# A per-image feed-forward with the weights standing in TensorE, and a weight split moved to a later stage

### What does this kernel compute?

```python
last = hidden_states[:, -1, :]
logits = gelu(last @ Wp1 + bp1) @ Wp2 + bp2
sel = argmax(softmax(logits))
h = gelu(einsum('bsh,bhf->bsf', hidden_states, W1[sel]) + b1[sel])   # 256 -> 512
reasoned = einsum('bsf,bfh->bsh', h, W2[sel]) + b2[sel]              # 512 -> 256
return hidden_states + 0.3 * (reasoned @ Wo + bo)
```

### Which lines change?

For each pair, both images' W1 and W2 are copied out of the experts' store. VectorE copies the first image's W1 and W2 (and the second image's W2 for pairs 0 and 1); ScalarE copies the second image's W1, and its W2 from pair 2 on. The copies land in the old buffers and in four that are free by then. The weights stand in TensorE, 32 columns at a time, and an image's 36 tokens are streamed; hidden features and result come out turned, so the transposes and the copies around them go. The second predictor's exponential becomes a tanh with arithmetic on VectorE. GpSimd waits for the last W2 product before it splits the second feed-forward's matrices; the three memsets stay behind the split in its order.

```diff
+COLUMNS = 32
+UP_SETS = 3
+W2_DVE = 2
...
+        def up_second(p):
+
+            return q[:, :, 0:FFN] if p % 2 else kqv[:, :, 0:FFN]
+
+        def down_second(p):
+
+            flat = hg.rearrange("p b n -> p (b n)") if p % 2 else sc.rearrange("p b n -> p (b n)")
+            return flat[:, 0:FC * EMB].rearrange("p (k n) -> p k n", k=FC)
...
             pool.wait_ge(S["kx_dve"], HALVES)
+            pool.memset(hgT.rearrange("p b k (i s) -> p (b k i) s", i=2)[:, :, SEQ:], 0.0)
             bias_step(3)
...
             pool.tensor_tensor(kv_lo, qkv[:, :, EMB:], kv_hi[:, :, :].bitcast(F32), ALU.subtract)\
                 .then_inc(S["kv_lo"], 1)
 
-            pool.wait_ge(S["pv_mm"], PAIRS)
+            pool.wait_ge(S["f2_mm"], PAIRS)
             pool.wait_ge(S["fw_in"], 32)
 
...
+            def second_matrix(p):
+
+                act.wait_ge(S["pick_ready"], p // HPAIRS + 1)
+                if p >= 2:
+
+                    act.wait_ge(S["f1_mm"], p - 1)
+                r = (2 * p + 1) % 8
+                second_expert[p] = act.value_load(pick[r:r + 1, p // HPAIRS, 0:1], min_val=0, max_val=EXP - 1)
+                act.activation(up_second(p), w1a[:, bass.ds(second_expert[p], 1), :, :], ACT.Copy)\
+                   .then_inc(S["w1_second"], 1)
+
             act.wait_ge(S["w1a_in"], 16)
-            e = act.value_load(pick[1:2, 0, 0:1], min_val=0, max_val=EXP - 1)
-            act.activation(w1s[:, 0, 1, :], w1a[:, bass.ds(e, 1), 1, :], ACT.Copy).then_inc(S["w1_second"], 1)
+            act.wait_ge(S["score_mm"], PAIRS)
+            second_matrix(0)
             square(1, 1)
             one_hot_columns(0)
+            second_matrix(1)
             inverse_root(1, 1)
             act.preload_act_table_set("gelu_and_others")
 
-            def second_matrix(p):
-
-                act.wait_ge(S["pick_ready"], p // HPAIRS + 1)
+            def down_matrix(p):
+
+                act.wait_ge(S["f2_mm"], p - 1)
+                act.activation(down_second(p), w2a[:, bass.ds(second_expert[p], 1), :, :], ACT.Copy)\
+                   .then_inc(S["w2_copied"], 1)
+
+            act.wait_ge(S["w2a_in"], 32)
...
+            def hidden_gelu(p):
+
+                act.wait_ge(S["f1_mm"], p + 1)
                 if p >= 2:
 
                     act.wait_ge(S["f2_mm"], p - 1)
...
+            for p in range(PAIRS):
+                hidden_gelu(p)
+                if p >= W2_DVE:
+                    down_matrix(p)
+                if p == 0:
+                    predictor_gelu(1)
                 if p == 1:
-                    predictor_gelu(1)
-                if 1 <= p <= PAIRS:
-                    second_matrix(p - 1)
-
+                    predictor_tanh(1)
                 if p == 2:
-                    act.preload_act_table_set("natural_log_exp_and_others")
-                    predictor_exp(1)
-                    act.preload_act_table_set("gelu_and_others")
+                    one_hot_columns(1)
+                if p + 2 < PAIRS:
+                    second_matrix(p + 2)
...
+                r = 2 * p % 8
                 e = dve.value_load(pick[r:r + 1, p // HPAIRS, 0:1], min_val=0, max_val=EXP - 1)
-                part = slice(0, 1 if p == 0 else CH)
-                dve.tensor_copy(w1s[:, p % 2, part, :], w1a[:, bass.ds(e, 1), part, :]).then_inc(S["w1_copied"], 1)
-
+                dve.tensor_copy(w1s[:, p % 2, :, :], w1a[:, bass.ds(e, 1), :, :]).then_inc(S["w1_copied"], 1)
+
+            def down_matrix(p, i):
+
+                if p >= 2:
+
+                    dve.wait_ge(S["f2_mm"], p - 1)
+                r = (2 * p + i) % 8
+                e = dve.value_load(pick[r:r + 1, p // HPAIRS, 0:1], min_val=0, max_val=EXP - 1)
+                dve.tensor_copy(down_second(p) if i else w2s[:, p % 2, :, :], w2a[:, bass.ds(e, 1), :, :])\
+                   .then_inc(S["w2_first"], 1)
+
+            one_hot(0)
             first_matrix(0)
-            one_hot(0)
             centre(1, 1, h)
-
-            for p in range(PAIRS + 4):
-                if p == 3:
-                    predictor_pick(1)
-                    one_hot(1)
-                if p + 1 < PAIRS:
-                    first_matrix(p + 1)
+            first_matrix(1)
+            dve.wait_ge(S["w2a_in"], 32)
+            down_matrix(0, 0)
+            down_matrix(0, 1)
+            scale(1, 1, xn)
+            first_matrix(2)
+            down_matrix(1, 0)
+            down_matrix(1, 1)
+            dve.wait_ge(S["bias_ready"], 1)
+            residual(0)
+            first_matrix(3)
+            predictor_logits(1)
+            predictor_pick(1)
+            one_hot(1)
+
+            def reasoned_rows(p):
+
+                dve.wait_ge(S["f2_mm"], p + 1)
+                dve.tensor_copy(rT[:, :, 2 * p * SEQ:2 * (p + 1) * SEQ],
+                                ps[:, 3 + p % 2, 0:CH * 2 * SEQ].rearrange("p (c n) -> p c n", c=CH))\
+                   .then_inc(S["r_ready"], 1)
+
+            for p in range(PAIRS):
+                reasoned_rows(p)
+                if p + 2 < PAIRS:
+                    down_matrix(p + 2, 0)
+                if p < HPAIRS:
+                    first_matrix(HPAIRS + p)
                 if p == 0:
...
+                    residual(1)
+                if p == HPAIRS - 1:
                     add_ffn(0)
-                if p == PAIRS:
+                if p == HPAIRS:
                     centre(2, 0, h)
...
+            def features_up(p):
+
+                if p >= UP_SETS:
+
+                    pe.wait_ge(S["f1_gelu"], p - UP_SETS + 1)
+                for i in range(2):
+                    pe.wait_ge(S["w1_second" if i else "w1_copied"], p + 1)
+                    w = up_second(p) if i else w1s[:, p % 2, :, :]
+                    toks = slice((2 * p + i) * SEQ, (2 * p + i + 1) * SEQ)
+                    for k in range(FC):
+                        o = 2 * SEQ * k + SEQ * i
+                        for c in range(CH):
+                            for at in range(0, 128, COLUMNS):
+                                pe.matmul(ps[at:at + COLUMNS, p % UP_SETS, o:o + SEQ],
+                                          w[:, c, 128 * k + at:128 * k + at + COLUMNS], xn[:, c, toks],
+                                          start=(i == 0 and k == 0 and c == 0), stop=False)
                 if p == 0:
                     pe.wait_ge(S["bias_ready"], 1)
                 pe.wait_ge(S["hot_columns"], p // HPAIRS + 1)
-                for i in range(2):
-                    last = pe.matmul(ps[64 * i:64 * i + 64, p % 2, :], hotT[:, 2 * p + i, :], bias_parts[:, 0:FFN],
-                                     start=False, stop=True)
+                for k in range(FC):
+                    o = 2 * SEQ * k
+                    last = pe.matmul(ps[:, p % UP_SETS, o:o + 2 * SEQ], bias_parts[:, 128 * k:128 * k + 128],
+                                     hotT[:, 2 * p:2 * p + 2, 0:SEQ], start=False, stop=(k == FC - 1))
                 last.then_inc(S["f1_mm"], 1)
 
-            def turn_rows(p):
+            def features_down(p):
                 pe.wait_ge(S["f1_gelu"], p + 1)
                 if p >= 2:
 
-                    pe.wait_ge(S["f1_T_ready"], p - 1)
-                for k in range(FC):
-                    part = slice(128 * k, 128 * k + 128)
-                    last = pe.transpose(ps[:, 2 + p % 2, part], hg[:, p % 2, part], ident)
-                last.then_inc(S["f1_t"], 1)
-
-            def rows_down(p):
-                pe.wait_ge(S["f1_T_ready"], p + 1)
-                pe.wait_ge(S["w2_copied"], p + 1)
-                if p >= 1:
-
-                    pe.wait_ge(S["f2_ready"], p)
+                    pe.wait_ge(S["r_ready"], p - 1)
+                for c in range(CH):
+                    o = 2 * SEQ * c
+                    pe.matmul(ps[:, 3 + p % 2, o:o + 2 * SEQ], bias_parts[:, FFN + 128 * c:FFN + 128 * c + 128],
+                              hotT[:, 2 * p:2 * p + 2, 0:SEQ], start=(c == 0), stop=False)
                 for i in range(2):
-                    pe.matmul(ps[64 * i:64 * i + 64, 4, 0:EMB], hotT[:, 2 * p + i, :], bias_parts[:, FFN:], start=True,
-                              stop=False)
-                for k in range(FC):
-                    for i in range(2):
-                        last = pe.matmul(ps[64 * i:64 * i + 64, 4, 0:EMB], hgT[:, p % 2, k, 64 * i:64 * i + 64],
-                                         down_weights(p, i, k), start=False, stop=(k == FC - 1))
+                    if p < W2_DVE:
+                        pe.wait_ge(S["w2_first"], 2 * p + i + 1)
+                    elif i == 0:
+                        pe.wait_ge(S["w2_first"], W2_DVE + p + 1)
+                    else:
+                        pe.wait_ge(S["w2_copied"], p - W2_DVE + 1)
+                    w = down_second(p) if i else w2s[:, p % 2, :, :]
+                    for c in range(CH):
+                        o = 2 * SEQ * c + SEQ * i
+                        for k in range(FC):
```

(153 more changed lines are left out.)

### What did one profiled run look like?

One profiled execution on the slowest core, in us unless ns is written; L12 is line 12 of the kernel. 1 busy time (PEld: TensorE's weight loads), 2 busy tenths in 40 slices (PEclk: granted clock), 3 DMA queues, 4 the chain that ended last, 5 costly groups with the idle time before them and its releaser, 6 DMA issues.

```text
span 313.3 us, 6605 instructions
## 1 busy us (share of the span) xinstructions
PE 285.1 (91%) x2341; PEld 229.6 (73%) x2341; DVE 201.2 (64%) x464; ACT 160.4 (51%) x314; POOL 123.2 (39%) x125
## 2 busy tenths in 40 slices
PE   8989999999998999979897999899987999999990
PEld 5968876773434455756566988899986999999890
DVE  0656776464587323989985797669485877644336
ACT  2646757565553453344515584656754675444400
POOL 7096575322892002000000069966796053223220
PEclk9999999999999999999999999999999999999997
DMA  7999300009999972800003000084228622211144
GB/s 234 411 439 429 144 3 3 2 8 325 291 159 180 178 108 71 355 6 0 0 3 142 2 0 2 0 319 168 81 66 284 230 67 85 88 50 37 41 141 130
DMA packets 24031, 41.39 MB, mean 132 GB/s; under 512 B 8032, under 2 KB 17864, under 8 KB 23488
## 3 DMA queue, kind: packets, MB, share of 16 engines
q1 hardware_dynamic: 15328, 34.11, 35.3%
q10 hardware_dynamic: 7024, 3.37, 5.7%
q0 software_dynamic: 1648, 3.50, 3.4%
HBM read 30.78 MB, written 10.19 MB: 131 GB/s over the span
## 4 chain that ended last, share of the span: by engine, by line
PE 68%; DVE 16%; ACT 8%; issue 5%; DMA 1%; DVEq 1%; ACTq 1%; SPq 0%
PE ps L1681 11%; PE ps L1683 10%; PE ps L1682 10%; PE ps L1661 4%; PE ps L1667 3%; PE ps L1883 3%; PE ps L1914 3%; PE ps L1756 3%; PE ps L1675 3%; PE ps L1770 3%; PE ps L1734 2%; PE ps L2280 2%; DVE acc L1646 2%; DMA X<-patches 1%; PE ps L1657 1%
## 5 line engine op out<-in xcount | busy, mean ns | idle before, releaser
L651 POOL TENSOR_TENSOR wslot<-wraw,wslot 128x352 fp32r<-128x352 f32 (+1 forms) x34 | 34.2, 1007 | 2.5
L693 POOL DMA_INDIRECT yd<-yrow,xrow x16 | 17.8, 1111 | 42.0 <-ACT yrow L1039 42.0
L667 POOL CAST rows<-cst 96x6 uint32<-96x6 f32 x2 | 0.3, 190 | 58.3 <-DVE xlo L1092 58.3
L898 ACT ACTIVATE wslot<-wraw 128x1408 fp32r<-128x1408 f32 (+1 forms) x19 | 21.2, 1121 | 1.9 <-issue 1.9
L1681 PE MATMUL ps<-wslot,xT_hi 128*128 x64 | 21.9, 343 | 0.0
L1683 PE MATMUL ps<-wslot,xT_hi 128*128 x64 | 20.6, 323 | 0.0
L1682 PE MATMUL ps<-wslot,xT_lo 128*128 x64 | 20.6, 323 | 0.0
L1883 PE MATMUL ps<-w1a,xn 128*64 x32 | 16.0, 607 | 0.5 <-issue 0.4
L1613 DVE TENSOR_TENSOR hp<-sil_t,ps 128x352 f32<-128x352 f32 x16 | 8.3, 520 | 12.4 <-PE ps L1683 8.6
L1883 PE MATMUL ps<-w1s,xn 128*64 128x512 f32 x32 | 15.6, 605 | 0.6 <-DVE w1s L1233 0.6
L707 ACT ACTIVATE sq<-xc 128x576 f32<-128x576 f32 x10 | 6.8, 682 | 17.7 <-DVE xc L1070 17.7
(11 more groups left out here) (295 smaller groups left out, 941.4 us busy)
## 6 DMA issues: line engine op xcount, KB each, us to landing
xd<-pad SPq DMA_DIRECT2D x1, 6144.0 KB, 43.7
wraw<-moe_gu SPq DMA_DIRECT2D x7, 704.0 KB, 6.0
w1a<-w1x SPq DMA_DIRECT2D x1, 4096.0 KB, 17.6
w2a<-w2x SPq DMA_DIRECT2D x1, 4096.0 KB, 25.4
wraw<-moe_down SPq DMA_DIRECT2D x6, 384.0 KB, 6.4
wraw<-moe_gu ACTq DMA_DIRECT2D x3, 704.0 KB, 4.5
xrow<-xd SPq DMA_DIRECT2D x16, 128.5 KB, 2.1
fw<-ffn_w SPq DMA_DIRECT2D x2, 1024.0 KB, 9.0
```

The source lines that it names most:

```text
L651: pool.tensor_tensor(lo[:, piece], raw[:, piece], hi[:, piece].bitcast(F32), ALU.subtract)\
L693: pool.indirect_dma_start(yd, bass.IndirectOffsetOnAxis(xrow[t % ROW_SLOTS][:, EMB:EMB + 1].bitcast(U32), 0), yrow[:, t % 2, :], None).the ...
L898: act.activation(hi, raw, ACT.Copy).then_inc(S["w_hi"], 1)
```

### How fast was the old version?

| | before |
|---|---|
| median of the runs | 316.14 us |
| the profiled execution's own time | 315.15 us |
| its span | 313.3 us |
| PE (TensorE matmul) busy | 285.1 us, 91% |
| PEld (weight load) busy | 229.6 us, 73% |
| DVE (VectorE) busy | 201.2 us, 64% |
| ACT (ScalarE) busy | 160.4 us, 51% |
| POOL (GpSimd) busy | 123.2 us, 39% |
| chain that ended last | PE 68%, DVE 16%, ACT 8%, issue 5% |
| granted TensorE clock, mean | 0.995 of full speed |

### Faster or slower?

Slower: a run takes 13.7% more time than it did.

The changed kernel takes 359.75 us, the median of four runs (358.06 to 361.74), against 316.35 us before: a ratio of 1.1371, with a 95% interval of 1.1282 to 1.146. The prediction of 318 us, range 311 to 324 us, was wrong by far. The profiled execution took 360.71 us, with a span of 358.9 us, 45.6 us more than before.

A forecast was written before the change was run, and what follows sets the result against it. Weight copies were to bind the stage, ending near 112 us; 14.5 us split, 1.7 us memsets and 1.5 us slot copies reach 129.7 us, as before. About 1 us VectorE and 1 us clock gave 318 us, range 311 to 324 us.

The forecast's parts named there:

- GpSimd's split: Between last W2 product and first key and value product: casts and subtractions 14.5 us, memsets 1.7 us, handing back 11 us gained.
- The step that failed: First feed-forward's stage: TensorE needs nearer 2.5 us a pair, so weight copies bind at 3.2 us; stage ends near 112 us.
- The clock behind the split: From the key and value products on: TensorE, idle some 10 us, may return at a lower granted clock; 1 us allowed.
- The microsecond that was set down for VectorE's changed order: Behind the slot copies: VectorE does the query minimum, centring and scaling there, about 1 us later.
- The strongest counter-case: First feed-forward's stage: copies overlap better, last down product near 107 us, kernel about 313 us; chance of faster 0.27.

### Why was the prediction wrong?

**The main cause: TensorE runs out of instructions.** The changed stage of the first feed-forward gives TensorE 2,125 matmuls between 71 and 151 us, where the stage before had 298 in 52 us. Each is two instructions, a weight load and a matmul, and the instructions come in blocks of 256, for 128 matmuls. TensorE stood still for 36.2 us, nearly all of it at the ends of blocks, waiting for nothing that the profile names, and the stage ended, with its last W2 product, 28.2 us later than before. Behind every one of the 15 gaps at a block's end it went on 1.2 to 1.6 us after a 16 KiB packet of the instruction queue had landed. With GpSimd's split put back ahead of the stage and two fills of a DRAM buffer moved behind it, the same products cut into 64 columns instead of 32, so into half the instructions, brought these gaps from 20.2 us to 0.2 us, and the stage ended 6.8 us sooner.

**The step that failed.** The prediction took the price of a 32-column matmul from a burst of thirty in the kernel before, some 2.5 us a pair of images, and concluded that TensorE would be quicker than the copies of the weights, which would set the pace at 3.2 us a pair. It put the supply of instructions at nothing. The price was right as long as instructions were there and the clock was full: 128 matmuls took about 1.1 us then, and 1.9 us at the low clock. But a burst of thirty fits in a block, and a pair needs more than two blocks, 262 matmuls or so. With the DMA engines quiet, a block mostly came 3.5 to 3.9 us after the one before. That makes 7.2 to 8.0 us a pair by supply alone, against the 5.3 us that the kernel before took in its steady state, from one W1 product to the next in its chain of waits:

```profile
103.95 1.87 PE ps L1883 x8
...
109.21 1.87 PE ps L1883 x8
```

So the stage loses even undisturbed: with the split and the fills out of the way it still ended at 137.12 us, 14.2 us later than before. Nor did the prediction have a low clock in the stage itself, where it stood at 0.50 from 90 to 110 us; there a pair's matmuls take some 3.9 us even with instructions at hand, more than the copies were to take. The copies never bound: no wait that the profile lists for TensorE in the stage was for a copied weight, and ScalarE was busy 4.7 to 6.5 us of each 20 us from 90 us on.

**What made the gaps longer.** The stage also holds loads of weights and two fills of a DRAM buffer, 6 MB of zeros and single words. While they ran, the gaps were 6.25, 4.88 and 6.08 us instead of the 0.6 to 2.2 us of most others, and the packets of instructions began 4.5 to 5.6 us after the block before instead of 1.0 to 1.3 us. With the two fills moved behind the stage, the waits fell from 36.2 to 20.7 us, the stage ended 12.9 us sooner, and the kernel took 342.95 us. A first gap of 3.81 us, beside the loads of weights, stayed at 3.54 us. The prediction named no such collision; the fill of zeros stands where it stood before, and it is the blocks of instructions that are new beside it.

**GpSimd's split: right, and it was shown alone.** The prediction had the split of the second feed-forward's matrices and the memsets put 17.7 us between the last W2 product and the first key and value product, the first product of linear attention that waits for GpSimd. It was 17.3 us, against 6.4 us before. With the split alone moved in the kernel before, the two faster of four runs took 324.42 and 326.15 us, 11.5 us more than the kernel before; with the split alone put back in the changed kernel, its span fell by 15.9 us, from 358.9 to 343.0 us. The prediction thought this would eat a gain. There was no gain to eat.

**The clock behind the split: the direction was right, 1 us was too little.** The part from the first key and value product to the end took 190.4 us, 6.4 us longer than before. 3.2 us of that lie in its first 39 us: TensorE came back at 0.74 of the full clock from 168 to 176 us. Another 2.9 us lie between 207 and 217 us, with a granted clock of 0.57 from 209 to 217 us. With the split put back this part took 184.5 us, as good as the 184.0 us of before, at a clock of 1.00. But with the fills moved and the split left late it took 185.5 us, and with the split moved alone in the kernel before 186.9 us. So behind a wait of 17 us there were 1.4 to 3.2 us more in these runs, and why the clock fell a second time in the changed kernel is not shown. The microsecond that was set down for VectorE's changed order is not to be seen.

**What the pieces add up to.** Of 45.6 us of span, putting the split and the fills back together gives 32.3 us, nearly the sum of 15.9 and 17.8 us. 13.3 us are left, with 20.2 us of gaps. Halving the instructions, with 64 columns, takes 6.4 us of these. All of these are single executions, and four of the changed kernel lay within 3.7 us of each other. The last 6.9 us (4.8 us against the kernel before as it ran beside) were not split further. In the kernel with 64 columns the clock lay at 0.50 from 90 to 110 us, where a pair took 7.45 us instead of 4.28 us at the full clock, so a low clock over some four pairs, 3.2 us each, is more than enough to account for it. No run held the clock up, so this remains argued and not shown.

**The strongest counter-case** had the copies overlapping better and the kernel at 313 us. The copies were beside the point.

### What carries over to other kernels?

Before cutting matmuls into narrow column tiles, count instructions and not only time: divide the stage's weight loads and matmuls by 256 and compare with the stage's length at the 3.5 to 3.9 us that a block mostly took here. A gap after every 128th matmul, in the middle of a product and put down to issue, is the mark of this, and the times of the instruction queue's packets show whether it is so. Fewer, wider tiles and quieter DMA queues made the gaps go or shrink here, though no kernel with the weights standing came below the 316 us of before. 64 columns went better than 32 in the one pair of runs that differed in nothing else; 128 columns left no gap either, but their weight loads stood open, and the kernel took 389 us and more. A burst that fits in one block tells nothing of a stream of them, and work that is moved behind a stage must be checked against what stands behind it in its own engine's order.

### What did the runs show of the hardware?

The supply of instructions has a pace of its own. With the DMA engines at a share of 0.02, blocks of 128 load and matmul pairs mostly began 3.5 to 3.9 us apart, whether the granted clock was 0.50 (from 90 to 110 us with the fills moved behind the stage) or 0.89 (from 130 to 151 us in the changed kernel); with fills and split both put back it was 3.3 to 4.1 us. While the DMA engines were busy, blocks in the changed kernel began 5.9 to 8.4 us apart (at 78.26, 84.19, 92.59 and 99.62 us, and at 111.02 and 119.24 us). The changed kernel's trace shows what the pace is made of. From the block that began at 103.35 us to the next at 107.19 us it was 1.13 us until a packet of 16,384 bytes began, 1.12 us until it had landed, and 1.59 us until TensorE went on. No packet there began before the block in front of it had.

The granted clock fell to the lower of its two levels, 1.2 GHz, with TensorE never idle: with 128 standing columns its records filled 20.00 of 20 us, and the clock was 0.50. What it did there was to load weights and stream 36 columns each time. In that run the clock came back behind products of 288 streamed columns, and fell again: a W1 product took 4.07 us right after them and the W2 product that followed 6.83 us. In the changed kernel it also stood at 1.00 from 114.1 to 117.4 us, in the middle of a wait of 6.08 us in which TensorE ran nothing. The Trainium skill, "TensorE: Matmul & The Clock Gate", section "Part 1: The HAM clock gate", has a monitor of how busy the engine was choose between these two levels; a busy share as the profile's records give it did not decide it here.

The load of weights goes with their columns where little is streamed: a record took 115 ns with 128 columns at the full clock, and with 64 columns 32 records came in 0.95 us, 30 ns each, or 59 ns in its column group if the two groups load side by side. The Trainium skill, on the same page in "Step-by-step: what each phase is for", has the time of a load scale with the column count; these two numbers agree.
